# Five instead of three of eight token groups of the second matrix product by seven quarter products, in one row, with two sets of PSUM banks

**Profiler page.** How to read it: one execution, slowest core, us unless ns; L and a number is a source line. 1 busy time by engine, 2 the same in 40 slices (tenths; PEclk the granted TensorE clock), 3 DMA queues, 4 the chain that set the end, 5 groups by cost and what they waited for, 6 DMA issues and landing times.

```text
span 479.1 us, 8742 instructions
## 1 busy us (share of the span) xinstructions
PE 468.8 (98%) x3143; PEld 338.9 (71%) x3143; DVE 322.2 (67%) x525; ACT 247.0 (52%) x461; POOL 97.1 (20%) x69
## 2 busy tenths in 40 slices
PE   8999999999999999999989999999998999999997
PEld 3688888888999999999965444444443448576663
DVE  2789956368344445445588899988778797657642
ACT  0326454554333323323379788888885867265300
POOL 2833290300000000000000000000000875246532
PEclk9999999999999999999999999999999999999999
DMA  8984522200349000000000176720002667998883
GB/s 290 387 294 155 197 90 88 82 8 1 75 100 175 0 1 0 0 0 0 1 1 1 43 300 287 318 111 0 0 0 97 208 223 260 328 355 288 300 287 118
DMA packets 38174, 65.50 MB, mean 137 GB/s; under 512 B 19056, under 2 KB 19200, under 8 KB 34560
## 3 DMA queue, kind: packets, MB, share of 16 engines
q1 hardware_dynamic: 37472, 64.04, 38.9%
q10 hardware_dynamic: 576, 1.05, 0.6%
q0 software_dynamic: 96, 0.01, 0.0%
HBM read 39.93 MB, written 20.97 MB: 127 GB/s over the span
## 4 chain that ended last, share of the span: by engine, by line
PE 93%; DVE 3%; ACT 2%; DMA 1%; issue 1%; DVEq 0%; ACTq 0%
PE bank L881 21%; PE bank L678 18%; PE bank L1012 14%; PE bank L715 12%; PE bank L721 12%; PE bank L1062 8%; PE bank L705 3%; PE bank L763 3%; PE bank L741 1%; DMA arena<-x_t 1%; ACT arena L1245 1%; DVE slot_max L1621 1%; DVE arena L1615 1%; ACT arena L1251 0%; DVE arena L1873 0%
## 5 line engine op out<-in xcount | busy, mean ns | idle before, releaser
L654 POOL TENSOR_SCALAR arena<-arena,bq 128x512 f32<-128x512 f32 x32 | 56.2, 1773 | 316.8 <-DVEq L1950 275.8
L881 PE MATMUL bank<-arena,w_words 128*128 128x512 f16 (+1 forms) x512 | 112.5, 379 | 0.4 <-issue 0.4
L1251 ACT ACTIVATE arena<-bank,bq,s_bits 128x512 f32<-128x512 f32 (+1 forms) x126 | 90.2, 768 | 21.7 <-PE bank L881 16.0
L881 PEld LDWEIGHTS bank<-arena,w_words 128*128 128x128 f16 x512 | 49.5, 98 | 58.5 <-issue 0.9
L1833 DVE TENSOR_REDUCE hid_parts<-arena 128x1 f32<-128x1024 f32 x60 | 70.7, 1213 | 13.1 <-ACT arena L1251 12.8
L1012 PE MATMUL bank<-arena,w2t 128*128 128x512 f16 x320 | 69.8, 379 | 0.8 <-DVE arena L1896 0.8
L715 PE MATMUL bank<-arena 128*128 x512 | 63.5, 277 | 0.0
L721 PE MATMUL bank<-arena 128*128 x512 | 62.4, 275 | 0.0
L715 PEld LDWEIGHTS bank<-arena 128*128 128x128 f32 x512 | 59.7, 192 | 0.6 <-issue 0.4
L721 PEld LDWEIGHTS bank<-arena 128*128 128x128 f32 x512 | 59.7, 192 | 0.0
L1012 PEld LDWEIGHTS bank<-arena,w2t 128*128 128x128 f16 x320 | 31.1, 98 | 38.3 <-issue 1.3
(11 more groups left out here) (118 smaller groups left out, 491.0 us busy)
## 6 DMA issues: line engine op xcount, KB each, us to landing
spill<-arena SPq DMA_DIRECT2D x12, 1024.0 KB, 3.9
arena<-spill SPq DMA_DIRECT2D x12, 1024.0 KB, 8.2
arena<-w SPq DMA_DIRECT2D x8, 1024.0 KB, 5.1
arena<-x_t SPq DMA_DIRECT2D x32, 256.0 KB, 3.4
y_t<-arena SPq DMA_DIRECT2D x32, 256.0 KB, 5.8
arena<-x_t SPq DMA_DIRECT2D x7, 1024.0 KB, 9.3
arena<-x_t ACTq DMA_DIRECT2D x4, 256.0 KB, 5.8
arena<-wx SPq DMA_DIRECT2D x4, 256.0 KB, 5.3
```

Of the source, the lines that this page charges most:

```text
L654: nc.gpsimd.tensor_scalar(xb(n)[:, d], xb(n)[:, d], bq2[:, d:d + 1], None, ALU.add).then_inc(xb_ready, 1)
L881: return nc.tensor.matmul(bank[:, at, :], w1t[:, k, f * P:(f + 1) * P], states_in[:, k, :], start=(k == 0), stop=(k == KT - 1))
L1251: return nc.scalar.activation(out[:, cols], bank[:, at, cols], ACT.Identity, bias=bq1[:, f:f + 1], scale=s1_bits[:, f:f + 1])
```

**Starting point.**

| what | value |
|---|---|
| median of 3 runs | 480.62 us |
| profiled execution, its own time | 480.94 us |
| its span in the profile | 479.1 us |
| PE busy | 468.8 us, 98% of the span |
| DVE, ACT, POOL busy | 322.2, 247.0, 97.1 us |
| chain that ended last, by engine | PE 93%, DVE 3%, ACT 2% |
| chain, L1012 (plain groups), L1062 (quarters) | 14%, 8% |
| GB/s in the last ten of 40 slices | 97 208 223 260 328 355 288 300 287 118 |
| granted TensorE clock | 9 in every slice (90% or more) |

**Task.**

```python
def quant_linear(x, w, b):
    xq, s_in = quant_act_uint8(x)              # scale from the maximum of all of x
    wq, s_w = quant_weight_int8_perchannel(w)
    bq = quant_bias_int32(b, s_in, s_w)
    return jnp.einsum('btd,fd->btf', xq, wq) + bq

h = jax.nn.relu(quant_linear(rnn(x), w1, b1))  # 512 -> 2048
y = x + quant_linear(h, w2, b2)                # 2048 -> 512
```

**Patch.** The order of the groups becomes P P Q Q Q Q Q P. Quarter groups alternate between banks 0 to 2 and 4 to 6. Spilled groups can be made by quarters too, so the whole group's quantised values and differences lie where its f32 values were fetched. ScalarE's and VectorE's lists, and the fetches, are put in a new order; the four differences of a group are spread over its takes and those of the group before it.

```diff
@@ -111,11 +111,11 @@
 LAST_TURN = GROUPS - 1
 
 SECOND_UNCHECKED = 2
-ORDER = (LAST, 3, 0, 5, 1, 6, 2, 7)
-BY_QUARTERS = (2, 4, 6)
-PLAIN = (0, 1, 3, 5, 7)
+ORDER = (LAST, 3, 0, 1, 2, 5, 6, 7)
+BY_QUARTERS = (2, 3, 4, 5, 6)
+PLAIN = (0, 1, 7)
 HALF_F = FT // 2
-CHAIN_BANK, PLAIN_BANK, OTHER_BANK = 0, 1, 2
+QUARTER_BANKS = ((0, 1, 2), (4, 5, 6))
 TAKEN = 5
 FIRST_BANK = (0, 1, 2, 3, 0, 1, 6, 4, 5, 2, 3, 0, 1, 6, 4, 5)
 SCALE_ROW_BANK, SCALE_BANK = 0, 1
@@ -266,17 +266,25 @@
             return part(at, 2 * GTOK).rearrange("p (e t) -> p e t", e=2)
 
 
+        def kept_at(g, f):
+            if g in SPILLED:
+                return places[SPILLED.index(g) * QUARTERS + f // QUARTERS] + f % QUARTERS * GTOK
+            return keep_at + g * keep_words + f * GTOK
+
+        def whole_half(g, c):
+            at = kept_at(g, c * HALF_F)
+            assert kept_at(g, c * HALF_F + QUARTERS) == at + quarter_words
+            return part(at, HALF_F * GTOK, F16).rearrange("p (a w e z) -> p a w e z", w=2, e=2, z=GTOK)
+
         def whole_ints(g, pair):
-            return part(keep_at + g * keep_words + pair * GTOK, GTOK, U16).rearrange(
-                "p (e t) -> p e t", e=2)
+            return part(kept_at(g, 2 * pair), GTOK, U16).rearrange("p (e t) -> p e t", e=2)
 
         def whole_part(g, c, t):
-            half = part(keep_at + g * keep_words + c * HALF_F * GTOK // 2, HALF_F * GTOK // 2, F16)
-            return half.rearrange("p (f t u) -> p f t u", f=HALF_F, t=2)[:, :, t, :]
+            return whole_half(g, c)[:, :, 0, :, t * HALF:(t + 1) * HALF]
 
         def whole_sum(g, m):
-            at = keep_at + g * keep_words + keep_words // 2 + (m - 1) * HALF_F * HALF // 2
-            return part(at, HALF_F * HALF // 2, F16).rearrange("p (f u) -> p f u", f=HALF_F)
+            held = whole_half(g, (m - 1) // 2)[:, :, 1, (m - 1) % 2, :]
+            return held.rearrange("p a (e u) -> p a e u", e=2)
         y_scaled = part((last_tiles + KT) * GTOK, GTOK)
         assert (last_tiles + KT + 1) * GTOK <= keep_at
         assert Q_SLOT[LAST] * KT * GTOK // 2 >= last_tiles * GTOK
@@ -600,15 +608,14 @@
             sp.wait_ge(relu_ready, 1)
             sp.wait_ge(own_ready, 1)
             load_again(1)
-            fetches = {0: (0, 1), 1: (2, 3, 4), 2: (5, 6, 7), 3: (8, 9), 4: (10, 11)}
+            fetches = {0: (2, 3), 1: (4, 5), 2: (6, 7), 3: (8,), 4: (9,), 5: (10, 11)}
+            fetch(0)
+            fetch(1)
             for n in range(GROUPS):
-                if n == 0:
-                    for k in fetches[0]:
-                        fetch(k)
                 store(n)
                 if n + 2 < GROUPS:
                     load_again(n + 2)
-                for k in fetches.get(n, ()) if n > 0 else ():
+                for k in fetches.get(n, ()):
                     fetch(k)
             for d in range(KT):
                 sp.wait_ge(y_stored[d], 16 * GROUPS)
@@ -1027,7 +1034,10 @@
                     for d in range(KT - 1):
                         if f == 0:
 
-                            if g > 0:
+                            if g == len(PLAIN) - 1:
+
+                                pe.wait_ge(y_ready, Y_RING + (BY_QUARTERS[-2] + 1) * KT)
+                            elif g > 0:
                                 pe.wait_ge(y_ready, Y_RING + PLAIN[g - 1] * KT + d + 1)
                         second_product(g, f, d)
                 pe.wait_ge(y_half, g + 1)
@@ -1060,7 +1070,8 @@
                 for f in range(HALF_F):
                     for j in range(2):
                         mm = nc.tensor.matmul(bank[:, at, j * HALF:(j + 1) * HALF],
-                                              weights[:, f, j * P:(j + 1) * P], hidden_quarter[:, f, :],
+                                              weights[:, f, j * P:(j + 1) * P],
+                                              hidden_quarter[:, f // 2, f % 2, :],
                                               start=(first and f == 0 and j == 0),
                                               stop=(f == HALF_F - 1), skip_group_check=True)
                 mm.then_inc(quarter_made, 1)
@@ -1068,23 +1079,27 @@
             def products_by_quarters(i):
                 g = ORDER[BY_QUARTERS[i]]
                 pe.wait_ge(whole_made, (i + 1) * PAIRS)
-                if i > 0:
-                    pe.wait_ge(y_ready, Y_RING + (BY_QUARTERS[i - 1] + 1) * KT)
-                quarter_product(CHAIN_BANK, w2_part(0, 0), whole_part(g, 0, 0), first=True)
-                quarter_product(PLAIN_BANK, w2_part(1, 0), whole_part(g, 1, 0), first=True)
+                chain_at, plain_at, other_at = QUARTER_BANKS[i % 2]
+                if i == 1:
+                    pe.wait_ge(y_ready, Y_RING + (PLAIN[1] + 1) * KT)
+                elif i > 1:
+                    pe.wait_ge(y_ready, Y_RING + (BY_QUARTERS[i - 2] + 1) * KT)
+                quarter_product(chain_at, w2_part(0, 0), whole_part(g, 0, 0), first=True)
+                quarter_product(plain_at, w2_part(1, 0), whole_part(g, 1, 0), first=True)
                 pe.wait_ge(w2_sums, 2)
+                pe.wait_ge(whole_sums, 4 * i + 2)
+                pe.wait_ge(quarter_taken, TAKEN * i + 1)
+                quarter_product(chain_at, w2_sum(1), whole_sum(g, 2))
+                quarter_product(other_at, w2_sum(0), whole_sum(g, 1), first=True)
+                pe.wait_ge(w2_sums, 4)
                 pe.wait_ge(whole_sums, 4 * i + 3)
-                pe.wait_ge(quarter_taken, TAKEN * i + 1)
-                quarter_product(CHAIN_BANK, w2_sum(1), whole_sum(g, 2))
-                quarter_product(OTHER_BANK, w2_sum(0), whole_sum(g, 1), first=True)
-                pe.wait_ge(w2_sums, 4)
                 pe.wait_ge(quarter_taken, TAKEN * i + 3)
-                quarter_product(CHAIN_BANK, w2_sum(2), whole_sum(g, 3))
+                quarter_product(chain_at, w2_sum(2), whole_sum(g, 3))
                 pe.wait_ge(quarter_taken, TAKEN * i + 4)
-                quarter_product(OTHER_BANK, w2_sum(3), whole_part(g, 1, 1))
+                quarter_product(other_at, w2_sum(3), whole_part(g, 1, 1))
                 pe.wait_ge(whole_sums, 4 * i + 4)
                 pe.wait_ge(quarter_taken, TAKEN * i + 5)
-                quarter_product(CHAIN_BANK, w2_part(1, 1), whole_sum(g, 4))
+                quarter_product(chain_at, w2_part(1, 1), whole_sum(g, 4))
 
             for n in range(GROUPS):
                 if n in BY_QUARTERS:
@@ -1391,9 +1406,9 @@
 
                 g = ORDER[BY_QUARTERS[i]]
                 for pair in range(first, end):
-                    if pair > 0:
-                        act.wait_ge(whole_made, i * PAIRS + pair)
-                    nc.scalar.activation(whole_ints(g, pair), keep[:, g, 2 * pair:2 * pair + 2, :],
+                    if g in SPILLED:
+                        act.wait_ge(fetched[2 * pair // QUARTERS], (SPILLED.index(g) + 1) * 16)
+                    nc.scalar.activation(whole_ints(g, pair), hidden_source(g, 2 * pair),
                                          ACT.Relu, scale=s_hid_inv[:, 0:1]).then_inc(whole_made, 1)
 
             def scale_output(i):
@@ -1418,14 +1433,13 @@
             whole_pairs(0, 6, 8)
             ring_pair(1, 10)
             ring_pair(1, 14)
-            for i in range(len(BY_QUARTERS)):
-                ring_pair(i + 2, 2)
-                scale_output(i + 1)
-                ring_pair(i + 2, 6)
-                if i + 1 < len(BY_QUARTERS):
-                    whole_pairs(i + 1, 0, PAIRS)
-                ring_pair(i + 2, 10)
-                ring_pair(i + 2, 14)
+            whole_pairs(1, 0, 2)
+            scale_output(1)
+            whole_pairs(1, 2, PAIRS)
+            for i in range(2, len(BY_QUARTERS)):
+                whole_pairs(i, 0, PAIRS)
+            for f in (2, 6, 10, 14):
+                ring_pair(2, f)
 
 
         @block.vector
@@ -1905,19 +1919,24 @@
             def difference(g, m, a, b):
                 nc.vector.tensor_tensor(whole_sum(g, m), a, b, ALU.subtract).then_inc(whole_sums, 1)
 
-            def first_sums(i):
-
+            def sum_1(i):
+                g = ORDER[BY_QUARTERS[i]]
+                dve.wait_ge(whole_made, i * PAIRS + PAIRS // 2)
+                difference(g, 1, whole_part(g, 0, 1), whole_part(g, 0, 0))
+
+            def sum_2(i):
                 g = ORDER[BY_QUARTERS[i]]
                 dve.wait_ge(whole_made, (i + 1) * PAIRS)
-                difference(g, 1, whole_part(g, 0, 1), whole_part(g, 0, 0))
-                difference(g, 3, whole_part(g, 1, 1), whole_part(g, 0, 1))
-
-            def second_sums(i):
-
-                g = ORDER[BY_QUARTERS[i]]
                 dve.wait_ge(whole_sums, 4 * i + 1)
                 difference(g, 2, whole_part(g, 1, 1), whole_sum(g, 1))
-                dve.wait_ge(whole_sums, 4 * i + 3)
+
+            def sum_3(i):
+                g = ORDER[BY_QUARTERS[i]]
+                difference(g, 3, whole_part(g, 1, 1), whole_part(g, 0, 1))
+
+            def sum_4(i):
```

(46 more changed lines are left out.)

**Forecast.** TensorE was taken to bound the kernel where the change acts: 480.62 - 3.16 for two groups made by quarters + 0.2 for stalls = 477.7 us. Range 477.2 to 479.8 us; chance of over 0.3% faster 0.82.

**After the run.** Faster: a run takes 0.59% less time than it did.

The changed kernel took 478.06 us (median of 6 runs, 477.68 to 478.91) beside 480.56 us of the kernel before: the ratio is 0.9941, with a 95% interval of 0.9925 to 0.9958, a gain of 2.0 to 3.6 us. In a second comparison on another occasion it took 477.96 us beside 481.10 us, ratio 0.9933 (0.9915 to 0.9950). It is faster; 3.16 us would be 0.9934.

What follows compares the result with a forecast made beforehand.

Steps and rivals of the forecast that it cites:

- the term of 2 x 1.58 us: On TensorE, two more groups go from plain at 13.81 us to quarters at 12.23, removing 3.16 us from the path.
- The stall: Waits of TensorE on work beside it in the row of quarter groups, expected to add 0.1 to 0.3 us in all.
- VectorE's sum: VectorE's takes and differences per quarter group, 11.9 us or some 11.5 with overlap, fit in 12.23 us with little slack.
- The second set of banks: Between quarter groups, it lets the last takes of one group run under the first products of the next; no separate size.
- The chain of store, load and bias: GpSimd starts 9 to 12 us after the group before in that buffer; tiles are wanted about 14 us after a group's end.
- the fetches fewer in each round: Fetches from the spill are fewer in each round than before, which helps; no size given.
- Its way to the other side: First takes of the last three quarter groups wait about 1.5 us for biased x; 4.5 us of stalls give 482.0; slower 0.06.

**Why the prediction was right.**

The forecast was 477.7 us, faster; measured were 478.06 us beside 480.56 of the kernel before and, a second time, 477.96 beside 481.10.

- **Main cause, shown.** TensorE ran without a stop through this stretch before and after, and the change takes two groups at 13.81 us and makes them at 12.23. The stretch from the first quarter group to the last plain one fell from 64.31 to 61.13 us, 3.18 us, and the span of the profiled run from 479.1 to 475.9. With three groups by quarters instead of five, and the rest of the change kept, the time was that of the kernel before (ratio 1.000, 0.999 to 1.001). So the term of 2 x 1.58 us was right, and nothing else in the change pays by itself.
- **The price of a group.** Seven eighths of the columns would be 12.08 us, not 12.23. The Trainium skill, "TensorE: Matmul & The Clock Gate", Part 1, gives a matmul in a row its columns at 2.4 GHz and about 2.5 ns more. An estimate from it is 112 x 109.2 ns = 12.23 us for quarters and 64 x 215.8 ns = 13.81 us for a plain group; the traces agree with both.
- **The stall, forecast at 0.1 to 0.3 us in all.** It has no support: in both profiled runs TensorE did not stop. The medians of the gain, 2.50 and 3.14 us, have intervals that hold 3.16, so the 0.3 to 0.4 us between forecast and measurement cannot be given a cause, and that it is so small is partly luck.
- **VectorE's sum was mis-sized.** It was put at 11.5 to 11.9 us of 12.23. Busy were 10.3 us: a take of two halves lasts 0.87, not 0.96, and a difference 1.22, not the 1.31 of the earlier mean, which makes 11.0, and each record overlaps the next by some 0.1 us. But "does the sum fit" was the wrong question too. What counts is the seam, the passage from one group to the next, where the third of a group's seven products waits until VectorE has added the first to the output (the first take). VectorE had 1.9 us of idle time in a group; yet 2.3 us of added work cost 1.11 us at a seam, so only 1.1 us of it are in hand there. With the same instructions and the differences all moved ahead of the first take, the kernel took 484.12 us.
- **The second set of banks.** The forecast said that it lets the last takes run under the next products. Shown: with one set the groups followed each other every 13.79 us and the kernel took 483.72 us. Without it a quarter group in a row costs what a plain one does.
- **The chain of store, load and bias.** The output buffer of a group is stored, loaded with the x of the group after next, and given its bias by GpSimd. The forecast had GpSimd start 9 to 12 us after the end of the group that was stored, nearly as late as it may; it started 7.4, 9.7 and 9.2 us after it, and in the tightest case had its two tiles ready about 0.4 us before they were wanted (an estimate from half of its four). Shown: with the fetches put back in the rounds of the kernel before, GpSimd began one group at 435.3 instead of 431.6 us, two seams lost 2.85 us, and the time was 480.99 us, that of the kernel before. The forecast also called the fetches fewer in each round; that is so for the middle rounds, not for the first and for a late one, where there are two more. Its way to the other side, 482.0 us through takes that wait for x, is thus real and lies one line of the queue's order away. With the fetches ahead of the loads it came to 483.37 us.

The gain is therefore the arithmetic's, and three companions of it (banks, spread differences, order of the fetches) are each needed to keep it: without any one of them 2.9 to 6.2 us are lost.

**What to carry to other kernels.**

Price a saving on the bounding engine by whole groups from the trace, then check what each group must now do beside it without the slack that a slower neighbour lent; check it at the seam, at the first wait of the next group, and not by the sum. When units of the fast kind stand in a row, the tail of one must have somewhere else to write, and a buffer that is stored and loaded again should not wait in a queue that is nearly full: memory that the pass itself has freed took the store out of that chain, and six groups by quarters then ran at 476.79 us without a stall in the profiled run (477.16 with the stall, a difference within the noise).

**What the runs showed of the hardware.**

- After 3.78 us without a matmul the granted clock was 0.52 for the next 3 us (1.2 GHz nearly throughout), which cost 1.4 us on top of the stall; stalls of 0.2 to 1.9 us at a seam left it at 1.00.
- The spill's fetches, stores and loads moved 248 to 311 GB/s in the groups of the changed kernel's row and up to 372 GB/s over 12 us where loads waited for no store; the stores of 256 KB on the chains that made TensorE wait took 7.0 to 10.9 us from issue to landing, where the median store of the same runs took 5.1 to 6.2 us.
- A difference of two f16 operands (128x2048) on VectorE took 1.22 us in most cases, also while GpSimd added the bias. Single ones took 1.41 to 1.64 us, each of them while GpSimd was busy. That GpSimd is the cause is not shown.
